# A macaron block on one core: GpSimd in place of VectorE writes the normalised rows of batches 1 to 3 (counted from 0)

## The chip, the core and the metric

The kernel runs on one core of a Trainium2 chip. The core has five engines with programs of their own that meet only at semaphores: TensorE (PE in the rows; PEld is its weight load), VectorE (DVE), ScalarE (ACT), GpSimd (POOL) and SyncE (SP, which here issues DMAs). The metric is the device time of one execution in microseconds; the profiler records one execution, and its span runs from the first to the last instruction.

## The reference, cut to what matters

The input is 2048 tokens of 128 features. A mixture of eight experts (capacity 320 each), causal attention with 16 heads of 64, and the same mixture again are added to it, each behind a layer norm without weights:

```python
def _layernorm(x, axis=-1, eps=1e-05):
    return (x - mean) / jnp.sqrt(var + eps)

x = x + 0.5 * ffn(_layernorm(x), ...)      # experts, first time
x = x + attn(_layernorm(x), Wq, ..., Wo)   # q, k, v = tanh(states @ W + b); 4 batches of 512 tokens
x = x + 0.5 * ffn(_layernorm(x), ...)      # experts, second time
```

The change is in the layer norm ahead of attention.

## The kernel before

The order of work is written out by hand for each engine, in one function per engine. Attention goes over 4 batches (b = 0 to 3) of 512 tokens and, in each, over 8 pairs of heads (r = 0 to 7). One pair is one *step* of every engine; the work of a pair is spread over four steps, and pair i = 8b + r is the one whose projections run in step (b, r).

In a step TensorE computes K and Q of pair i (`kq`, line 872), the scores of pair i-1 (`scores`, lines 895 and 902, three chunks), then the context of the first head of pair i-2 (`context`, lines 934 to 936), V of pair i (line 882), the transposition of the finished context of pair i-3 (line 674, from `cn`), and the context of the second head of pair i-2. ScalarE takes tanh and the exponentials; P, the unnormalised softmax of a pair (tile `Pf`, or `Wf` for odd pairs), is an fp32 tile that is split for the matmuls into two fp16 parts, `Ph` (high) and `Pl` (low).

- VectorE casts the high part of chunk 0 and of chunk 1 (`p_high`, line 1411), and between and behind them divides the context of the two heads by the sums (`normalise`: `rden` line 1421, `cn` line 1425). Then it subtracts for the low part of chunks 1 and 2 (`p_low`, line 1416).
- GpSimd subtracts for the low part of V (`v_low`, tile `Vl`) and, when the high part of chunk 0 is there, for the low part of chunk 0 (`p_low`); both are line 417.

The second-head context waits for the `cn` of the first head. A first-head context waits for all low parts of its pair: `Vl`, GpSimd's `Pl` and VectorE's two `Pl`.

Before a batch can enter the projections its rows are normalised, in four tiles of 128 rows (tile `xa`), and transposed on TensorE into a bank (`norm_x`); ScalarE copies the bank to `XH` and VectorE takes the low part `XL`. Three tables give the steps in which this is done for batches 1, 2 and 3: `X_STATS` (mean and variance), `X_APPLY` ((0, 3), (1, 1) and (2, 1): scale and rows) and `X_TURN` ((0, 5), (1, 2) and (2, 2): transposition, ahead of that step's scores). For batch 1 there are thus two steps from rows to transposition; for batches 2 and 3 it is the next step. `norm_next` does VectorE's part at the head of its step, ahead of `p_high`; there `x_apply` runs three small operations for the reciprocal deviation (`ln_scale`, lines 1088 to 1090) and then the rows:

```python
def ln_apply(dst, first_tile, tiles, done, each=False, wide=P):
    for t in range(tiles):
        row = X[:, first_tile + t, :]
        last = dve.tensor_scalar(dst[:, t, 0:wide], row[:, 0:wide], row[:, MEAN:RSTD], row[:, RSTD:ROW],
                                 ALU.subtract, ALU.mult)
```

TensorE's `norm_x` waits for each tile of `xa` by itself.

Of the kernel before, what the change touches and what calls it, by code (L numbers as in the profile page):

```python
# [33 lines left out]
ALU = mybir.AluOpType  # L34
# [6 lines left out]
GT = 4  # L41
# [4 lines left out]
NUM, WT, MEAN, RSTD, ROW = P, P + 1, P + 2, P + 3, P + 4  # L46
# [20 lines left out]
X_STATS, X_APPLY, X_TURN = {(0, 1): 1, (1, 0): 2, (2, 0): 3}, {(0, 3): 1, (1, 1): 2, (2, 1): 3}, {(0, 5): 1, (1, 2): 2, (2, 2): 3}  # L67

X_NORM, B_NORM = (NS, NS + 1, NS + 2, NS + 4), (NS + 3, NS + 5, NS + 6, NS + 7)
# [3 lines left out]
SHADOW = NPAIR - 1 - GT  # L73

B1_COL, WROW_COL, BO_COL, GW_COL, B2_COL, ROWS = 0, 32, 56, 57, 65, 73
LAST = P - 1
# [18 lines left out]
def macaron(nc, x_d, wq, bq, wk, bk, wv, bv, wo, bo, gate_w, w1, b1, w2, b2, out):  # L95
    ctx = ExitStack()
    with ctx:
        def sb(name, shape, dt):
            return ctx.enter_context(nc.sbuf_tensor(name, shape, dt))
# [4 lines left out]
        def sem(name):  # L104
            return ctx.enter_context(nc.semaphore(name))
# [12 lines left out]
        X = sb("X", [P, NT, ROW], F32)  # L118
        XN = sb("XN", [P, NT, P], F32)
        xa = sb("xa", [P, GT, P], F32)  # L120
# [110 lines left out]
        S = {n: sem(n) for n in names}  # L231
# [114 lines left out]
        def _(pool):  # L346
# [29 lines left out]
            def inv_std(n, k0, tiles):  # L376

                a = slice(k0, k0 + tiles)
                pool.wait_ge(S["var_ready"], n + 1)
                pool.tensor_tensor(r0[:, a], ve[:, a], mhalf[:, a], ALU.pow).then_inc(S["rs_pow"], 1)  # L380
# [38 lines left out]
            def v_low(i, u):  # L419
                pool.wait_ge(S["v_hi"], i + 1)  # L420
                low(Vl[u][:], Tv[u][:].rearrange("p (t h d) -> p t h d", t=GT, h=2), Vh[u][:, :, :, 0:HD], S["v_lo"])

            def p_low(s, u):
                pool.wait_ge(S["p_hi"], 2 * s + 1)
                low(Pl[u][:, :, 0:GN], Pf[u][:, :, 0:GN], Ph[u][:, :, 0:GN], S["p_lo_p"])

            def step(b, r, score=True, between=None, behind=None):
                i, u = NPAIR * b + r, r % 2
                if score:
                    v_low(i - 1, 1 - u)  # L430
                if between:
                    between()
                if score:
                    p_low(i - 1, 1 - u)
                if behind:
                    behind()

            def x_inv_std(g):
                inv_std(X_NORM[g], 0, GT)

            def batch_inv_std(b):
                inv_std(B_NORM[b], 0, GT)

# [3 lines left out]
            def dispatch_tile(b, t):  # L447
                if t == 0:
                    pool.wait_ge(S["idx_ready"], NS + b + 1)
                at = GT * b + t  # L450
                pool.indirect_dma_start(disp[1], bass.IndirectOffsetOnAxis(ap=idx[:, at:at + 1], axis=0),
                                        X[:, at, :], None).then_inc(S["scattered"], 16)

            for r in range(NPAIR):
                step(0, r, score=r > 0, between=(lambda: x_inv_std(X_STATS[0, r])) if (0, r) in X_STATS else None)
            pool.wait_ge(S["slots_empty"], 32)
            for r in range(NPAIR):
                step(1, r, between=(lambda: batch_inv_std(0)) if r == 4 else (lambda: x_inv_std(2)) if r == 0 else None)

            for b in range(2, NG):  # L460
                for r in range(NPAIR):
                    early = (lambda: x_inv_std(X_STATS[b, r])) if (b, r) in X_STATS else None
                    step(b, r, between=(lambda: batch_inv_std(b - 1)) if r == 4 else early,
                         behind=(lambda: dispatch_tile(b - 2, r - SHADOW - 1)) if r > SHADOW else None)
            step(NG, 0)
            batch_inv_std(NG - 1)
            for e in range(2):
                pool.wait_ge(xe_in[e], 32)
# [596 lines left out]
        def _(dve):  # L1065
# [17 lines left out]
            def ln_scale(n, first_tile, k0, tiles):  # L1083

                s = Steps(dve, S["scale_step"], 3 * n, 3)
                dve.wait_ge(S["rs_pow"], n + 1)
                a = slice(k0, k0 + tiles)
                s.done(dve.tensor_tensor(ra[:, a], r0[:, a], r0[:, a], ALU.mult))
                s.done(dve.scalar_tensor_tensor(rb[:, a], ra[:, a], -0.5, ve[:, a], ALU.mult, ALU.mult))
                s.done(dve.scalar_tensor_tensor(X[:, first_tile:first_tile + tiles, RSTD], rb[:, a], 1.5, r0[:, a], ALU.add, ALU.mult))  # L1090
                s.end()
# [6 lines that stand above are left out]
                    if each:  # L1098
                        last.then_inc(done, 1)
                if not each:  # L1100
                    last.then_inc(done, 1)
# [288 lines left out]
            def x_apply(g):  # L1390

                ln_scale(X_NORM[g], GT * g, 0, GT)
                if g:
                    dve.wait_ge(S["xa_ps"], g)
                ln_apply(xa, GT * g, GT, S["xa_ready"], each=True, wide=LAST)

            def x_low(g):
# [3 lines left out]

            x_stats(0)
            x_apply(0)
            x_low(0)

            def p_high(s, u, c):
                at = scored(s, u, c)[0]
                dve.wait_ge(S["exp_done"], 3 * s + c + 1)
                if s >= 2:
                    dve.wait_ge(S["ctx_ps"], 2 * (s - 2) + 2)  # L1410
                dve.tensor_copy(Ph[u][:, :, at], Pf[u][:, :, at]).then_inc(S["p_hi_last" if c == 2 else "p_hi"], 1)  # L1411

            def p_low(s, u, c):
                at = scored(s, u, c)[0]
                dve.wait_ge(*((S["p_hi_last"], s + 1) if c == 2 else (S["p_hi"], 2 * s + c + 1)))
                dve.tensor_tensor(Pl[u][:, :, at], Pf[u][:, :, at], Ph[u][:, :, at], ALU.subtract).then_inc(S["p_lo_v"], 1)  # L1416

            def normalise(c, u, h, bank=cx):
                heads = bank[:, 0:GT * (HD + 1)].rearrange("p (t d) -> p t d", d=HD + 1)
                dve.wait_ge(S["ctx_ps"], 2 * c + h + 1)  # L1420
                dve.reciprocal(rden[h][:], heads[:, :, HD]).then_inc(S["rden_ready"], 1)
                if h == 0 and not (isinstance(c, int) and c < 2):
                    dve.wait_ge(S["ct_ps"], c - 1)
                dve.wait_ge(S["rden_ready"], 2 * c + h + 1)
                dve.tensor_tensor(cn[u][:, :, HD * h:HD * h + HD], heads[:, :, 0:HD],  # L1425
                                  rden[h][:].unsqueeze(2).broadcast_to([P, GT, HD]), ALU.mult).then_inc(S["ctxn"], 1)

            def step(b, r, score=True, mix=True, between=None):
                i, u = NPAIR * b + r, r % 2
                if between:  # L1430
                    between()
                if score:
                    p_high(i - 1, 1 - u, 0)
                if mix:
                    normalise(i - 2, u, 0)
                if score:
                    p_high(i - 1, 1 - u, 1)
                if mix:
                    normalise(i - 2, u, 1)
                if score:  # L1440
                    p_low(i - 1, 1 - u, 1)
                    if i - 1 not in LOADED:
                        p_high(i - 1, 1 - u, 2)
                    p_low(i - 1, 1 - u, 2)
# [16 lines left out]
            def norm_next(b, r):  # L1461

                if (b, r) in X_STATS:
                    x_stats(X_STATS[b, r])
                if (b, r) in X_APPLY:
                    x_apply(X_APPLY[b, r])
                if (b, r) in X_TURN:
                    x_low(X_TURN[b, r])
# [8 lines left out]
            for b in range(1, NG):  # L1477
                for r in range(NPAIR):
# [13 lines left out]
                    between = {4: add_and_measure}  # L1492
# [50 lines left out]
```

## Time and profile before

| | us |
|---|---|
| median of 3 runs (432.76 to 434.9) | 432.78 |
| the profiled execution | 435.66 |
| span of its trace | 433.9 |
| TensorE busy in the span | 393.4 |
| VectorE busy | 310.7 |
| ScalarE busy | 262.2 |
| GpSimd busy | 203.9 |

Times in the rows are from the start of the span. What lies outside the span is 435.66 - 433.9 = 1.76 us. An engine's busy share is a mean over stages with different limits.

### The profile page before, as it was taken

The numbers are of one execution on the slowest core, as the hardware profiler recorded it, in microseconds if no ns is written. First come the engines' busy times: TensorE is split into PE (matmuls) and PEld (weight loads), VectorE is DVE, ScalarE is ACT, GpSimd is POOL, SyncE is SP. The second block draws the span as 40 slices with busy tenths as digits, with TensorE's granted clock in tenths as the row PEclk, the third lists the DMA queues.
The fourth block names the chain that finished last, engine by engine and source line by source line (L and its number), as shares of the span: only waits on it lengthen the run. The fifth ranks groups of instructions, "written<-read, shape, count | busy, mean of one in ns | idle before, by whom it ended". The sixth has DMA issues, their size and how long they took to land.

```text
span 433.9 us, 11254 instructions
## 1 busy us (share of the span) xinstructions
PE 393.4 (91%) x4538; PEld 298.0 (69%) x4538; DVE 310.7 (72%) x828; ACT 262.2 (60%) x416; POOL 203.9 (47%) x172
## 2 busy tenths in 40 slices
PE   1889799688999999999999999999998989799992
PEld 0856577446788877688887687888686875557671
DVE  7787777628978897399888499877589797544321
ACT  5803554138888887588897388888387761134450
POOL 5485144346344563265463167645157560431456
PEclk9999999959999999999999999999999999989997
DMA  7953742126000000000000000000000010116521
GB/s 246 372 203 85 212 125 94 38 80 241 2 3 2 4 2 2 2 26 3 2 2 4 0 27 14 10 8 2 2 27 8 14 40 2 44 56 178 184 91 38
DMA packets 26252, 27.03 MB, mean 62 GB/s; under 512 B 2768, under 2 KB 21663, under 8 KB 25928
## 3 DMA queue, kind: packets, MB, share of 16 engines
q1 hardware_dynamic: 23766, 22.02, 16.2%
q0 software_dynamic: 2304, 4.25, 3.0%
q8 instruction: 36, 0.59, 0.5%
q14 instruction: 16, 0.13, 0.1%
q10 hardware_dynamic: 130, 0.04, 0.0%
HBM read 18.30 MB, written 9.58 MB: 64 GB/s over the span
## 4 chain that ended last, share of the span: by engine, by line
PE 73%; DVE 16%; issue 4%; ACT 2%; DMA 2%; POOL 1%; POOLq 0%; DVEq 0%; SPq 0%; ACTq 0%
PE sc L902 10%; PE pj L872 8%; PE sc L744 7%; PE pj L753 6%; DVE Pl L1416 5%; PE tT L951 5%; PE cx L934 5%; PE cx L936 4%; PE cx L935 4%; PE pj L882 4%; PE tT L674 4%; DVE Ph L1411 3%; PE pj L902 2%; PE pj L951 2%; PE sc L895 2%
## 5 line engine op out<-in xcount | busy, mean ns | idle before, releaser
L902 PE MATMUL sc<-Tq,Tk 64*128 64x128 f32 (+2 forms) x640 | 78.6, 345 | 0.0
L934 PE MATMUL cx<-Vh,Ph 128*128 128x65 f16 x630 | 64.8, 196 | 6.5 <-DVE cn L1425 3.0
L902 PEld LDWEIGHTS sc<-Tq,Tk 64*128 64x128 f32 x640 | 62.3, 187 | 11.6
L934 PEld LDWEIGHTS cx<-Vh,Ph 128*128 128x128 f16 x630 | 57.7, 98 | 12.6 <-DVE cn L1425 5.2
L935 PE MATMUL cx<-Vl,Ph 128*128 128x64 f16 x630 | 64.5, 194 | 0.0
L936 PE MATMUL cx<-Vh,Pl 128*128 128x65 f16 x630 | 64.3, 194 | 0.0
L1411 DVE CAST Ph<-Pf 128x1024 f16<-128x1024 f32 (+1 forms) x42 | 47.3, 1126 | 16.5 <-ACT Pf L598 16.5
L935 PEld LDWEIGHTS cx<-Vl,Ph 128*128 128x128 f16 x630 | 58.1, 99 | 0.6 <-issue 0.3
L936 PEld LDWEIGHTS cx<-Vh,Pl 128*128 128x128 f16 x630 | 58.3, 98 | 0.0
L511 ACT ACTIVATE hT<-sc,RT 128x320 f32<-128x320 f32 x64 | 33.7, 527 | 31.8 <-PE sc L744 31.2
L417 POOL TENSOR_TENSOR Vl<-Tv,Vh 128x512 f16<-128x512 f32 x16 | 19.4, 1214 | 59.6 <-ACT Vh L590 59.6
L417 POOL TENSOR_TENSOR Pl<-Pf,Ph 128x1024 f16<-128x1024 f32 x16 | 34.1, 2133 | 21.0 <-DVE Ph L1411 21.0
L417 POOL TENSOR_TENSOR Pl<-Wf,Ph 128x1024 f16<-128x1024 f32 x16 | 35.7, 2232 | 13.3 <-DVE Ph L1411 13.3
L598 ACT ACTIVATE Wf<-sc,pshift 128x1024 f32<-128x1024 f32 x32 | 35.7, 1115 | 9.8 <-PE sc L902 7.1
L598 ACT ACTIVATE Pf<-sc,pshift 128x1024 f32<-128x1024 f32 x32 | 35.5, 1114 | 7.9 <-PE sc L902 5.3
L744 PE MATMUL sc<-xeT,W 128*128 128x320 f32 x128 | 37.2, 434 | 3.1 <-issue 2.3
L1411 DVE CAST Ph<-Wf 128x1024 f16<-128x1024 f32 (+1 forms) x37 | 35.5, 959 | 5.3 <-ACT Wf L598 5.3
L902 PE MATMUL pj<-Tq,Tk 64*128 64x128 f32 x256 | 38.8, 272 | 0.0
L417 POOL TENSOR_TENSOR Vl<-Wf,Vh 128x512 f16<-128x512 f32 x16 | 21.4, 1338 | 34.9 <-ACT Vh L590 34.8
L753 PE MATMUL pj<-hT,W 128*128 128x320 f32 x128 | 36.8, 433 | 0.0
L576 ACT ACTIVATE Tk<-pj,am 128x512 f32<-128x512 f32 x32 | 22.0, 687 | 22.2 <-PE pj L872 22.2
L902 PEld LDWEIGHTS pj<-Tq,Tk 64*128 64x128 f32 x256 | 33.5, 188 | 0.0
(254 smaller groups left out, 1009.5 us busy)
## 6 DMA issues: line engine op xcount, KB each, us to landing
W<-in_L_ffn_w SPq DMA_DIRECT2D x32, 256.0 KB, 3.0
disp<-empty SPq DMA_DIRECT2D x2, 1320.0 KB, 7.8
XE<-disp SPq DMA_DIRECT2D x18, 132.0 KB, 2.4
X<-xmid SPq DMA_DIRECT2D x4, 256.0 KB, 3.2
out<-X SPq DMA_DIRECT2D x4, 256.0 KB, 2.3
XR<-disp SPq DMA_DIRECT2D x18, 33.0 KB, 2.2
X<-in_L_attn_states SPq DMA_DIRECT2D x2, 256.0 KB, 3.2
X<-in_L_attn_states SPq DMA_DIRECT2D x1, 512.0 KB, 5.2
```

The costliest lines, as they stand in the source:

```text
L417: pool.tensor_tensor(dst, src, hi, ALU.subtract).then_inc(done, 1)
L511: act.activation(hT[e % 2][:, ft, :], hbank[ft][:, 0:CAP], ACT.Relu, bias=RT[:, B1_COL + k:B1_COL + k + 1]).then_inc(S["h_ready"], 1)
L598: act.activation(Pf[u][:, :, at], source, ACT.Exp, scale=0.125, bias=pshift[:]).then_inc(S["exp_done"], 1)
L744: mm(hbank[ft][:, 0:CAP], W1[e % 2][:, P * ft:P * ft + P], xeT[e % 2][:], start=True, stop=True).then_inc(S["h_ps"], 1)
L753: last = mm((pj0, pj1)[e % 2][:, 0:CAP], W2[e % 2][:, ft, :], hT[e % 2][:, ft, :], start=ft == 0, stop=ft == FT - 1)
L872: last = mm(ps[:], wpart(w, wl, r), (XL if xl else XH)[:, bass.ds(GN * b, GN)], start=t == 0, stop=t == 2)
L902: m = mm(score_bank(h, c)[:, o + x:o + y], Tk[u][half(h), q:q + P], Tq[u][half(h), q + x:q + y], start=False, stop=last and (c, h) != (2, 0))
L934: mm(bank[:, o:o + HD + 1], Ph[u][:, h, a:a + P], Vh[u][:, kt, h, :], start=kt == 0, stop=False)
L935: mm(bank[:, o:o + HD], Ph[u][:, h, a:a + P], Vl[u][:, kt, h, :], start=False, stop=False)
L936: last = mm(bank[:, o:o + HD + 1], Pl[u][:, h, a:a + P], Vh[u][:, kt, h, :], start=False, stop=kt == qt)
L951: last = mm(ps[:], Wf[:, 3072 + P * r:3072 + P * r + P], CT[:, r, :], start=r == 0, stop=r == NPAIR - 1)
L1411: dve.tensor_copy(Ph[u][:, :, at], Pf[u][:, :, at]).then_inc(S["p_hi_last" if c == 2 else "p_hi"], 1)
```

## The change

`x_apply` of VectorE now ends behind `ln_scale` for batches 1 to 3; the four row operations of each batch are issued by GpSimd, as the last thing of its step, behind `p_low`. GpSimd waits for the last operation of `ln_scale` (`scale_step`) and for the transposition that last read `xa` (`xa_ps`). Batch 0 stays on VectorE.

```diff
+            def x_apply(g):
+
+                pool.wait_ge(S["scale_step"], 3 * X_NORM[g] + 3)
+                pool.wait_ge(S["xa_ps"], g)
+                for t in range(GT):
+                    row = X[:, GT * g + t, :]
+                    pool.tensor_scalar(xa[:, t, 0:LAST], row[:, 0:LAST], row[:, MEAN:RSTD], row[:, RSTD:ROW],
+                                       ALU.subtract, ALU.mult).then_inc(S["xa_ready"], 1)
+
+            def apply_next(b, r):
+                if (b, r) in X_APPLY:
+                    x_apply(X_APPLY[b, r])
+
...
             for r in range(NPAIR):
-                step(1, r, between=(lambda: batch_inv_std(0)) if r == 4 else (lambda: x_inv_std(2)) if r == 0 else None)
+                step(1, r, between=(lambda: batch_inv_std(0)) if r == 4 else (lambda: x_inv_std(2)) if r == 0 else None,
+                     behind=lambda: apply_next(1, r))
...
                 ln_scale(X_NORM[g], GT * g, 0, GT)
                 if g:
-                    dve.wait_ge(S["xa_ps"], g)
+                    return
                 ln_apply(xa, GT * g, GT, S["xa_ready"], each=True, wide=LAST)
```

VectorE's rows of the program around the head of step (1, 1), before the change; `ra`, `rb` and `X` are `ln_scale`, and `Ph<-Pf` are the casts of chunks 0 and 1:

```order
L1416 TENSOR_TENSOR Pl<-Wf,Ph 128x2x256 [waits p_hi_last]
L1088 TENSOR_TENSOR ra<-r 128x4 [waits rs_pow]
L1089 SCALAR_TENSOR_TENSOR rb<-ra,ve 128x4 [waits scale_step]
L1090 SCALAR_TENSOR_TENSOR X<-rb,r 128x4 [waits scale_step]
L1096 TENSOR_SCALAR xa<-X 128x127 [waits xa_ps,scale_step]
L1096 TENSOR_SCALAR xa<-X 128x127 x3
L1411 CAST Ph<-Pf 128x2x512 [waits ctx_ps,exp_done]
L1421 RECIPROCAL rden<-cx 128x4 [waits ctx_ps]
L1425 TENSOR_TENSOR cn<-cx,rden 128x4x64 [waits rden_ready,ct_ps]
L1411 CAST Ph<-Pf 128x2x512 [waits ctx_ps,exp_done]
```

The same place of VectorE's program with the change (its line numbers are 15 higher):

```order
L1431 TENSOR_TENSOR Pl<-Wf,Ph 128x2x256 [waits p_hi_last]
L1103 TENSOR_TENSOR ra<-r 128x4 [waits rs_pow]
L1104 SCALAR_TENSOR_TENSOR rb<-ra,ve 128x4 [waits scale_step]
L1105 SCALAR_TENSOR_TENSOR X<-rb,r 128x4 [waits scale_step]
L1426 CAST Ph<-Pf 128x2x512 [waits ctx_ps,exp_done,scale_step]
L1436 RECIPROCAL rden<-cx 128x4 [waits ctx_ps]
L1440 TENSOR_TENSOR cn<-cx,rden 128x4x64 [waits rden_ready,ct_ps]
L1426 CAST Ph<-Pf 128x2x512 [waits ctx_ps,exp_done]
```

The four row operations are gone between the scale and the cast of chunk 0. GpSimd's rows from step (1, 0) to the head of step (1, 2), with the change:

```order
L380 TENSOR_TENSOR r<-ve,mhalf 128x4 [waits var_ready]
L417 TENSOR_TENSOR Pl<-Wf,Ph 128x2x512 [waits p_hi]
L417 TENSOR_TENSOR Vl<-Tv,Vh 128x512 [waits v_hi]
L417 TENSOR_TENSOR Pl<-Pf,Ph 128x2x512 [waits p_hi]
L447 TENSOR_SCALAR xa<-X 128x127 [waits xa_ps,scale_step]
L447 TENSOR_SCALAR xa<-X 128x127 x3
L417 TENSOR_TENSOR Vl<-Wf,Vh 128x512 [waits v_hi]
L417 TENSOR_TENSOR Pl<-Wf,Ph 128x2x512 [waits p_hi]
```

The two rows of line 447 are new; the rest stands as before. The same four operations come behind `p_low` in steps (0, 3) and (2, 1).

## Rows read from the trace of the kernel before

**Rows 1.** Page: busy time of each engine, share of the span and instructions.

```profile
PE 393.4 (91%) x4538; PEld 298.0 (69%) x4538; DVE 310.7 (72%) x828; ACT 262.2 (60%) x416; POOL 203.9 (47%) x172
```

**Rows 2.** Busy time by stretch, from one first-head context to the next.

```profile
core 0: us, PE busy (x) PEld busy (x) DVE busy (x) ACT busy (x) POOL busy (x), PEclk, DMA share, GB/s
113.55:121.42 7.87, 7.41 (x120) 5.94 (x119) 7.80 (x13) 6.73 (x10) 3.27 (x2) 1.00 0.01 2
129.08:136.25 7.17, 7.17 (x120) 5.96 (x121) 5.58 (x10) 5.83 (x8) 3.57 (x2) 1.00 0.01 2
157.69:166.11 8.42, 7.85 (x126) 6.45 (x125) 7.63 (x16) 6.84 (x10) 3.29 (x2) 1.00 0.01 2
224.30:232.72 8.42, 7.85 (x126) 6.45 (x125) 7.62 (x16) 6.84 (x10) 3.27 (x2) 1.00 0.01 2
```

**Rows 3.** Timeline of TensorE: start, us, instruction, idle before and its releaser.

```profile
121.42 0.19 PE L934 MATMUL cx<-Vh,Ph 128*128 128x65 f16 x1 [0.41 <-DVE Pl L1416]
...
159.28 0.61 PE L674 MATMUL tT<-identf,cn 128*128 128x128 f32 x4
160.46 0.20 PE L934 MATMUL cx<-Vh,Ph 128*128 128x65 f16 x1 [0.57 <-DVE cn L1425]
...
162.67 0.60 PE L674 MATMUL tT<-identf,xa 128*128 128x128 f32 x4
163.11 0.50 PE L895 MATMUL sc<-maskn,identb 128*128 128x128 bf16 x6
```

**Rows 4.** Timeline of VectorE, steps (0, 3) and (1, 1).

```profile
115.65 2.30 DVE L1411 CAST Ph<-Pf 128x1024 f16<-128x1024 f32 x1
...
118.42 2.75 DVE L1416 TENSOR_TENSOR Pl<-Pf,Ph 128x1024 f16<-128x1024 f32 x2
...
158.06 1.11 DVE L1096 TENSOR_SCALAR xa<-X 128x127 f32<-128x127 f32 x4
159.09 0.69 DVE L1411 CAST Ph<-Pf 128x1024 f16<-128x1024 f32 x1
...
160.31 2.23 DVE L1411 CAST Ph<-Pf 128x1024 f16<-128x1024 f32 x1
...
163.01 1.82 DVE L1416 TENSOR_TENSOR Pl<-Pf,Ph 128x1024 f16<-128x1024 f32 x2
```

**Rows 5.** Timeline of GpSimd, the same steps.

```profile
115.26 2.14 POOL L417 TENSOR_TENSOR Pl<-Pf,Ph 128x1024 f16<-128x1024 f32 x1 [2.04 <-DVE Ph L1411]
119.49 1.13 POOL L417 TENSOR_TENSOR Vl<-Wf,Vh 128x512 f16<-128x512 f32 x1 [2.09 <-ACT Vh L590]
...
159.86 2.13 POOL L417 TENSOR_TENSOR Pl<-Pf,Ph 128x1024 f16<-128x1024 f32 x1 [2.25 <-DVE Ph L1411]
164.65 1.15 POOL L417 TENSOR_TENSOR Vl<-Wf,Vh 128x512 f16<-128x512 f32 x1 [2.66 <-ACT Vh L590]
```

**Rows 6.** Timeline of VectorE and of GpSimd, where VectorE starts first.

```profile
152.26 0.69 DVE L1411 CAST Ph<-Wf 128x1024 f16<-128x1024 f32 x1
...
152.38 2.56 POOL L417 TENSOR_TENSOR Pl<-Wf,Ph 128x1024 f16<-128x1024 f32 x1
```

**Rows 7.** Timeline of GpSimd: durations of its operations by size.

```profile
1.86 0.29 POOL L356 TENSOR_SCALAR_AFFINE_SELECT identf<-identf 128x128 f32<-128x128 f32 x1 [0.24 <-POOL lower L353]
2.11 0.29 POOL L356 TENSOR_SCALAR_AFFINE_SELECT identb<-identb 128x128 bf16<-128x128 bf16 x1
...
98.23 1.11 POOL L417 TENSOR_TENSOR Vl<-Tv,Vh 128x512 f16<-128x512 f32 x1 [5.22 <-ACT Vh L590]
99.45 1.04 POOL L380 TENSOR_TENSOR r<-ve,mhalf 128x4 f32<-128x4 f32 x1
100.48 2.12 POOL L417 TENSOR_TENSOR Pl<-Pf,Ph 128x1024 f16<-128x1024 f32 x1
```

**Rows 8.** Timeline of ScalarE: exponentials of chunk 0, and the high part of V.

```profile
112.36 1.11 ACT L598 ACTIVATE Pf<-sc,pshift 128x1024 f32<-128x1024 f32 x1 [0.34 <-PE sc L902]
...
156.51 1.11 ACT L598 ACTIVATE Pf<-sc,pshift 128x1024 f32<-128x1024 f32 x1 [0.34 <-PE sc L902]
...
163.94 0.63 ACT L590 ACTIVATE Vh<-Wf 128x512 f16<-128x512 f32 x1
```

More of the change, by code:

```diff
@@ L454, in _ @@
             for r in range(NPAIR):
-                step(0, r, score=r > 0, between=(lambda: x_inv_std(X_STATS[0, r])) if (0, r) in X_STATS else None)
+                step(0, r, score=r > 0, between=(lambda: x_inv_std(X_STATS[0, r])) if (0, r) in X_STATS else None,
+                     behind=lambda: apply_next(0, r))
             pool.wait_ge(S["slots_empty"], 32)
             for r in range(NPAIR):
-                step(1, r, between=(lambda: batch_inv_std(0)) if r == 4 else (lambda: x_inv_std(2)) if r == 0 else None)
+                step(1, r, between=(lambda: batch_inv_std(0)) if r == 4 else (lambda: x_inv_std(2)) if r == 0 else None,
+                     behind=lambda: apply_next(1, r))
             for b in range(2, NG):
@@ L463, in _ @@
                     step(b, r, between=(lambda: batch_inv_std(b - 1)) if r == 4 else early,
-                         behind=(lambda: dispatch_tile(b - 2, r - SHADOW - 1)) if r > SHADOW else None)
+                         behind=(lambda: dispatch_tile(b - 2, r - SHADOW - 1)) if r > SHADOW else (lambda: apply_next(b, r)))
             step(NG, 0)
```

## Prediction

> **What bounds the kernel now.** First the busy shares: TensorE is busy for 91% of the span, VectorE for 72%, GpSimd for 47% [rows 1]. Such means hide stages, so the second view is the busy time by stretch, from one first-head context to the next [rows 2]. The reader should compare its rows: an undisturbed step takes 7.17 us, all of it TensorE. Step (0, 3), from 113.55, takes 7.87, which is 0.70 more. The steps from (1, 1) to (1, 2) and from (2, 1) to (2, 2) take 8.42 each; 0.44 of that is the transposition of the new batch (162.67 to 163.11 in [rows 3]), so 8.42 - 7.17 - 0.44 = 0.81 is left in each. These three places, which I call A, B and C, are where the row operations stand, and 0.70 + 2 x 0.81 = 2.32 us is all that the change can give back.
>
> The third view says what the excess is. At B the second-head context starts at 160.46, after 0.57 us of idle ended by VectorE's `cn` [rows 3]. The transposition ahead of it started at 159.28 and takes 0.44 like the other one, so the context could have started at 159.72: 0.74 us of the 0.81. `cn` is late because VectorE did the rows first, from 158.06 to 159.09 [rows 4]. At A TensorE idles for 0.41 us at 121.42, ended by the low part of P on VectorE. So VectorE is on the path in these places, and in the steps between them it is not.
>
> The fourth view is the two timelines side by side [rows 4, 5]. VectorE's cast of chunk 1 takes 2.23 us at 160.31, where a cast of the same size takes 0.69 at 159.09. GpSimd's subtraction ran from 159.86 to 161.99; the cast ends at 162.54, 0.55 behind it. At A it is the same: GpSimd to 117.40, the cast to 117.95. The cast stands still while GpSimd works. The pair of low parts on VectorE takes 1.82 us at 163.01 but 2.75 at 118.42, where GpSimd's `Vl` came in at 119.49. The other way round, a cast that started first at 152.26 made GpSimd's subtraction 2.56 us long instead of 2.13 [rows 5, 6].
>
> **What the change removes.** Twelve operations of VectorE, four in each place; they advance it by 159.09 - 158.06 = 1.03 us a place [rows 4]. The cast of chunk 0 can take that time: its exponentials ended at 156.51 + 1.11 = 157.62 at B and at 113.47 at A [rows 8]. At B `cn` of the first head is then ready ahead of 159.72 and the 0.74 us of TensorE is free. The three operations of the scale stay where they are.
>
> **What it adds: the price of a row operation on GpSimd.** The trace has none. From below: the select over 128 x 128 also has one input, and two of them start 2.11 - 1.86 = 0.25 us apart [rows 7]. From above: the subtractions take 1.11 for 512 and 2.12 for 1024 elements, so 1.97 ns an element and 0.10 fixed, and 0.35 for 127. The row operation has one streamed input, but must also fetch two numbers for each partition; I take 0.33, so 1.32 us for four, and keep 0.25 and 0.35.
>
> The Trainium skill ("GPSIMD Engine Reference", section 4.1, Engine selection) puts one-input elementwise work on GpSimd at roughly line rate. At the 1.2 GHz that it gives, 127 elements would be an estimate of 0.11 us each, and the sum below would be a gain of about 1.9 us; the select's 0.25 speaks against it.
>
> **What these operations hold up.** GpSimd's low part starts 159.86 - 159.09 = 0.77 behind the cast of chunk 0 and takes 2.13 [rows 4, 5]. With the cast at 158.06 it ends at 160.96. The four rows follow at once, as the subtraction followed the small power at 100.48 without a gap [rows 7], and end at 162.28. Four things come of it.
>
> 1. TensorE's new transposition would be due at 162.67 - 0.74 = 161.93. It waits for the last tile until 162.28; with 0.07 for the signal (`cn` ended at 160.39 ahead of 160.46) and 0.11 for that tile, the scores start at 162.46 in place of 163.11. That is 0.65 us ahead.
> 2. The cast of chunk 1 has waited since about 159.3. If GpSimd goes on without letting go, it ends 0.55 behind the rows, at 162.83 (before: 162.54). So VectorE, freed of 1.03 us, is 0.29 later from here.
> 3. Its low parts start 163.01 - 162.54 = 0.47 behind the cast, at 163.30. Meanwhile the earlier scores have moved ScalarE's high part of V, and GpSimd's `Vl` behind it, from 164.65 to about 164.0 [rows 5, 8]. That is now in the middle of VectorE's pair, which then takes 2.75 us, as at A, and ends at 166.05.
> 4. The first-head context of the next step starts 121.42 - 121.17 = 0.25 behind the pair, at 166.30, in place of 166.11. What was won ahead of the scores is lost here, and 0.19 more.
>
> With p for one row operation the loss at B is 4p - 1.13; C is the same, since its stretch has the same numbers [rows 2]. At A the cast of chunk 0 starts at about 113.5, the low part ends at 116.40, the rows at 117.72, the cast of chunk 1 at 118.27 instead of 117.95: a loss of 4p - 1.00 = 0.32, which the low parts carry to the context at 121.42. The transposition there is two steps away, so nobody waits for the rows themselves.
>
> Queued behind the rows on GpSimd is only `Vl` of the next pair; it is asked for at 119.49 and 164.0, behind the rows' end, so the rows do not delay it.
>
> **The sum.** 0.32 + 2 x 0.19 = 0.70 us of loss. On the profiled execution, 435.66, that is 436.4; the median of the runs was 432.78, so the prediction is 433.5. With p = 0.25 it is a gain of 0.26 (432.5), with 0.35 a loss of 0.94 (433.7). Between the places and behind C TensorE is the bound, so a shift is handed on to the end unchanged.
>
> **Rivals.**
>
> *The waiting cast goes first, then the rows run together.* The cast has waited for 1.6 us when the low part ends; nothing in the rows shows GpSimd starting its next operation against a waiting VectorE. Then the cast ends at 161.51, the rows at 162.83, the scores start at 163.01 (0.10 ahead), the low parts run from 162.83 to 164.65 and `Vl` comes only behind them. At A the context is up to 0.70 ahead. Gain 0.9 (431.9); with p = 0.25, 1.5 (431.2).
>
> *Every operation takes its turn in order of arrival.* Then the cast comes first, and then rows and low parts alternate at B: rows to 161.84 and 162.17, VectorE's first low part (1.1 us) to 163.3, a row to 163.6, the second low part (0.6) to 164.2, and the last row ends at 164.55. The scores start at 164.73, 1.62 late, twice; A gains 0.70. Loss 2.5 us: 435.3. For it speaks that both engines are seen to wait for whoever started earlier [rows 4 to 6]; against it, that neighbouring selects overlap (0.29 long, 0.25 apart [rows 7]), so that GpSimd may never be found idle between two rows. It decides against the change from the point where VectorE's first low part gets in between two of the last three rows. The Trainium skill ("SBUF — State Buffer", Who interferes with whom) has this as its rule: whichever of the two engines issues first gets the shared port pair for a whole instruction, and the other blocks. The two waits just named agree with that.
>
> *The operation is dearer on GpSimd.* By the formulas above the loss is 12p - 3.26 in all: nothing at 0.27, 2.16 us at 0.45. The power over only 4 elements takes 1.04 us [rows 7], so size alone does not set a price there; at 1.04 for each the loss would be 9.2 us (442.0). I think a price over 0.45 unlikely for a subtraction and a multiplication, but not out of reach.
>
> *The change does nothing.* VectorE's rows moved into time in which it would have stood behind GpSimd anyway, and the two effects cancel: 432.8.
>
> **How the numbers follow.** What a measurement here can tell from no change is about 0.5%, or 2.16 us. Forecast, with p up to 0.45: 0.45. Cast first: 0.18, of which 0.05 reach past 0.5% with all three places freed. Order of arrival: 0.13, two thirds of it past 0.5%. Dearer operation: 0.16. Nothing: 0.08. So faster 0.06, same 0.70, slower 0.24. The range goes from the cheap end of the first rival to the order of arrival: 431.3 to 435.5. Left out are the dear operation's upper part and a full 2.32 of gain.
>
> **What would show it.** In the changed trace: four operations on GpSimd right behind its low part at A, B and C, 0.25 to 0.35 apart; the second-head context at B with no idle ahead of it; the cast of chunk 1 ending about 0.55 behind the last row; scores some 0.65 ahead at B, and the next first-head context with an idle ahead of it that ends with VectorE's `Pl`. If the cast runs between the low part and the first row, it is the first rival; if low parts stand between rows and TensorE idles ahead of the transposition of `xa`, the second. Rows over 0.45 apart would make the prediction wrong on the slow side.

## The result, and the profile after

| | before | changed |
|---|---|---|
| median, us (6 runs each) | 432.77 | 443.28 |
| lowest to highest, us | 432.32 to 434.9 | 440.83 to 446.62 |
| profiled execution, us | 435.66 | 446.22 |
| span of its trace, us | 433.9 | 444.5 |

The ratio is 1.0225 (95% interval 1.0183 to 1.0267): 2.2% slower, clear of the spread of the runs (whether by more than 2% the interval leaves open), where 433.5 and a range from 431.3 to 435.5 stood in the prediction. The runs of the changed kernel lie in two groups, 440.8 to 441.1 with a mean granted clock of 0.970 to 0.981, and 445.4 to 446.6 with 0.962 to 0.965; the profile is one of the second group, so the sums from its trace below hold for that execution.

The page of the changed kernel, busy time and granted clock, answers to [rows 1]:

```profile
PE 400.1 (90%) x4538; PEld 302.5 (68%) x4538; DVE 307.8 (69%) x816; ACT 262.4 (59%) x416; POOL 219.9 (49%) x184
...
PEclk9999999869999997999998999999999998969998
```

VectorE is 2.9 us less busy and GpSimd 16.0 us more, for twelve operations. The clock has new dents in the middle of the span, where [rows 2] show 1.00.

Where the time went is read best from the start of each step's scores on TensorE (the first matmul with `maskn`), after minus before. Step (4, 0) is the one behind the last batch. Only differences along the row count; the first column is what the stretch ahead of A brought along, and the clock of that stretch (86 to 98 us) lies between 0.57 and 1.00 in the profiles of this case, whatever the kernel:

| start of scores in step | (0, 3) | (0, 5) | (0, 7) | (1, 1) | (1, 2) | (1, 3) | (2, 1) | (2, 2) | (2, 3) | (4, 0) |
|---|---|---|---|---|---|---|---|---|---|---|
| changed, us | -0.62 | -1.31 | +0.09 | +0.08 | +3.29 | +5.68 | +5.66 | +8.79 | +10.39 | +10.43 |

So A first gives 0.69 and then takes 1.40; B takes 3.21 and then 2.39 more; C takes 3.13 and 1.60; behind C nothing moves. In all 11.0 us of loss: 0.70 at A, 5.60 at B, 4.73 at C.

The same as busy times by stretch (changed kernel; columns as in [rows 2]). The third line is step (1, 1) to (1, 2), where [rows 2] have 8.42 us, the fourth is a part of it behind the wait, and the last is (2, 1) to (2, 2):

```profile
112.92:120.10 7.18, 7.18 (x121) 5.98 (x119) 5.30 (x9) 6.35 (x9) 6.38 (x5) 1.00 0.00 0
120.10:128.65 8.55, 7.68 (x125) 6.47 (x124) 7.95 (x9) 7.68 (x11) 6.06 (x4) 1.00 0.01 2
...
157.77:171.72 13.95, 11.23 (x124) 8.53 (x122) 7.22 (x12) 6.95 (x10) 8.55 (x7) 0.76 0.00 1
166.60:171.60 5.00, 5.00 (x37) 4.20 (x34) 1.38 (x2) 2.23 (x3) 1.26 (x2) 0.52 0.00 0
229.97:243.04 13.07, 10.05 (x124) 7.82 (x123) 7.24 (x12) 6.95 (x10) 8.80 (x7) 0.87 0.01 1
```

The first line is A, now an undisturbed step of 7.18; its bill comes in the next two steps, in which TensorE twice waits for VectorE's low parts:

```profile
128.65 0.19 PE L949 MATMUL cx<-Vh,Ph 128*128 128x65 f16 x1 [0.87 <-DVE Pl L1431]
...
136.28 0.19 PE L949 MATMUL cx<-Vh,Ph 128*128 128x65 f16 x1 [0.41 <-DVE Pl L1431]
```

Between 166.60 and 171.60 the granted clock is 0.52, the lower of its two levels (1.2 GHz), right behind a wait of TensorE. What it waited for is in its timeline at B (start, us, instruction, idle before and its releaser):

```profile
162.44 0.30 PE L689 MATMUL tT<-identf,xa 128*128 128x128 f32 x1 [0.26 <-POOL xa L447]
164.54 0.47 PE L689 MATMUL tT<-identf,xa 128*128 128x128 f32 x1 [1.80 <-POOL xa L447]
165.34 0.48 PE L689 MATMUL tT<-identf,xa 128*128 128x128 f32 x1 [0.33 <-POOL xa L447]
166.13 0.47 PE L689 MATMUL tT<-identf,xa 128*128 128x128 f32 x1 [0.32 <-POOL xa L447]
```

The four transpositions that stood together at 162.67 [rows 3] are strung out over 3.7 us, each behind its row operation. GpSimd's timeline at A, then at B, answers to [rows 5]:

```profile
113.71 2.14 POOL L417 TENSOR_TENSOR Pl<-Pf,Ph 128x1024 f16<-128x1024 f32 x1 [1.11 <-DVE Ph L1426]
115.84 5.61 POOL L447 TENSOR_SCALAR xa<-X 128x127 f32<-128x127 f32 x4
121.41 1.13 POOL L417 TENSOR_TENSOR Vl<-Wf,Vh 128x512 f16<-128x512 f32 x1
122.50 2.13 POOL L417 TENSOR_TENSOR Pl<-Wf,Ph 128x1024 f16<-128x1024 f32 x1
...
158.91 2.14 POOL L417 TENSOR_TENSOR Pl<-Pf,Ph 128x1024 f16<-128x1024 f32 x1 [1.22 <-DVE Ph L1426]
161.02 5.06 POOL L447 TENSOR_SCALAR xa<-X 128x127 f32<-128x127 f32 x4
167.84 1.12 POOL L417 TENSOR_TENSOR Vl<-Wf,Vh 128x512 f16<-128x512 f32 x1 [1.76 <-ACT Vh L605]
```

Four rows take 5.06 and 5.61 us. One row operation by itself, from the view of the tile `xa` (duration in ns: least, median, most):

```profile
L447 POOL TENSOR_SCALAR xa<-X x12: 812/1266/2202, 115.8 to 237.5; 128x127 f32<-128x127 f32 x12
L1111 DVE TENSOR_SCALAR xa<-X x4: 339/344/376, 86.5 to 87.3; 128x127 f32<-128x127 f32 x4
```

The least, 0.81, agrees with the distance of the last two transpositions at B (0.79), which were each waiting for a row while VectorE stood still; the longer ones lie beside work of VectorE. VectorE's timeline in the same places, to be read against [rows 4]:

```profile
114.60 1.80 DVE L1426 CAST Ph<-Pf 128x1024 f16<-128x1024 f32 x1
...
116.87 1.81 DVE L1431 TENSOR_TENSOR Pl<-Pf,Ph 128x1024 f16<-128x1024 f32 x2
...
121.84 3.34 DVE L1426 CAST Ph<-Wf 128x1024 f16<-128x1024 f32 x1
...
159.52 2.08 DVE L1426 CAST Ph<-Pf 128x1024 f16<-128x1024 f32 x1
...
162.06 1.82 DVE L1431 TENSOR_TENSOR Pl<-Pf,Ph 128x1024 f16<-128x1024 f32 x2
```

At B the cast ends at 161.60, again 0.55 behind the low part, although the rows followed the low part without a gap: the waiting cast went first. The pair of low parts then takes its undisturbed 1.82 us (162.06 to 163.88), in the middle of the rows. So it is GpSimd that steps aside: 4 x 0.81 = 3.24 of the 5.06 is its own work, and the other 1.82 is time in which VectorE's cast and low parts went on. That it is as long as VectorE's pair is chance, as a part of it lies behind the cast.

### The profile page after: what moved, and what is told of

Read it like the earlier page. It is cut to its first block, busy times and chain, and to the rows that moved or that the text cites. A ratio compares the mean times of both kernels' runs of the same rounds, so it can differ in the third digit from the quotient of the medians.

```text
span 444.5 us, 11254 instructions
## 1 busy us (share of the span) xinstructions
PE 400.1 (90%) x4538; PEld 302.5 (68%) x4538; DVE 307.8 (69%) x816; ACT 262.4 (59%) x416; POOL 219.9 (49%) x184
## 4 chain that ended last, share of the span: by engine, by line
PE 72%; DVE 12%; issue 6%; POOL 6%; ACT 3%; POOLq 0%; DVEq 0%; ACTq 0%
PE sc L917 11%; PE pj L887 7%; PE sc L759 7%; PE pj L768 7%; PE tT L966 5%; PE cx L949 5%; DVE Pl L1431 4%; PE cx L951 4%; PE cx L950 4%; PE pj L897 3%; PE tT L689 3%; DVE Ph L1426 3%; PE pj L917 2%; POOL xa L447 2%; PE sc L910 2%
## 5 line engine op out<-in xcount | busy, mean ns | idle before, releaser
L917 PE MATMUL sc<-Tq,Tk 64*128 64x128 f32 (+2 forms) x640 | 82.1, 356 | 0.0
L917 PEld LDWEIGHTS sc<-Tq,Tk 64*128 64x128 f32 x640 | 65.1, 194 | 12.1 <-issue 1.0
L1426 DVE CAST Ph<-Pf 128x1024 f16<-128x1024 f32 (+1 forms) x42 | 46.0, 1094 | 15.8 <-ACT Pf L613 15.6
L917 PE MATMUL pj<-Tq,Tk 64*128 64x128 f32 x256 | 40.4, 280 | 0.0
L917 PEld LDWEIGHTS pj<-Tq,Tk 64*128 64x128 f32 x256 | 35.1, 196 | 0.0
```

The costliest lines, as they stand in the source:

```text
L917: m = mm(score_bank(h, c)[:, o + x:o + y], Tk[u][half(h), q:q + P], Tq[u][half(h), q + x:q + y], start=False, stop=last and (c, h) != (2, 0))
```

## The experiments

Theory: a row operation costs 0.81 us on GpSimd and gives way to VectorE, so the rows are 3 us late for a transposition in the next step, and TensorE's clock falls behind that wait. The rivals were that the harm comes from the work on GpSimd wherever it stands, that the clock has no part in it, and that the price is something else than the operation. Differences of step starts are taken within each trace from (0, 3) on, as above.

### Batch 1 alone

```diff
-                if (b, r) in X_APPLY:
+                if X_APPLY.get((b, r)) == 1:
                     x_apply(X_APPLY[b, r])        # GpSimd
...
-                if g:
+                if g == 1:
                     return                        # VectorE
+                if g:
+                    dve.wait_ge(S["xa_ps"], g)
```

> Only batch 1 has its rows on GpSimd; batches 2 and 3 have them on VectorE again. The trace of the changed kernel puts 11.0 us of loss, counted from step (0, 3): 0.7 at A, 5.6 at B and 4.7 at C. Theory 1 (the rows are dear on GpSimd, and the harm is TensorE's wait for them at B and C, with what its clock loses there): about 0.7 us slower than before, 433 to 434, and the two levels of the changed kernel's times (441 and 446) are gone. Rival (the harm comes from GpSimd's row operations as such, wherever they stand, by holding VectorE or what is queued behind): a third of the whole, 3.5 us slower, about 436.

Measured: 433.41 against 433.17, ratio 0.9996 (0.9976 to 1.0016). The trace takes 0.39 at A and nothing after it. The rows on GpSimd are little harm in themselves; the rival's 436 is out.

### TensorE kept at work while it waits

```diff
                 if g:
                     pe.wait_ge(S["x_lo"], g)
+                    if g >= 2:
+                        keep_busy(16, tT)
```

> The changed kernel with 16 matmuls of 512 columns, whose results nobody reads, ahead of the transposition of batches 2 and 3, so that TensorE works while it waits for the rows. Theory 1 (part of the loss is the clock, granted at 0.6 in the stretch behind B): the granted clock stays at 1.00 behind B and C, the runs come out at one level, at or a little under the lower one, 440 to 441, and the wait itself, 3.2 us a place, remains. Rival (all of the loss is the wait, and the two levels come from somewhere else): the levels of 441 and 446 remain, or the extra matmuls cost time of their own, 442 to 447.

Measured: 440.8 (437.98 to 442.4), ratio 1.0154 (1.010 to 1.0209). The runs did not come to one level, so that part of the expectation missed. Why they spread is not shown. In the trace the steps say what was asked: B takes 3.14 and C 3.13, and nothing is added behind either, where the changed kernel added 2.39 and 1.60. The stretches from (1, 1) to (1, 2), and from (2, 1) on:

```profile
157.91:169.41 11.50, 11.29 (x141) 7.99 (x139) 6.63 (x12) 6.95 (x10) 8.30 (x6) 1.00 0.01 1
229.68:239.13 9.45, 9.25 (x95) 5.96 (x92) 4.79 (x7) 5.01 (x8) 7.41 (x6) 1.00 0.01 2
```

The clock stays at 1.00. The extra matmuls cost nothing of their own, as TensorE still stands idle for 0.21 us ahead of the last transposition at B, until its row is there. The wait is worth 3.1 us a place, the clock behind it 4.0 of the 11.0 us of the profiled execution.

### Two constants in place of the statistics; half the columns

```diff
-                    pool.tensor_scalar(xa[:, t, 0:LAST], row[:, 0:LAST], row[:, MEAN:RSTD], row[:, RSTD:ROW],
+                    pool.tensor_scalar(xa[:, t, 0:LAST], row[:, 0:LAST], 0.5, 1.5,                              # e3
+                    pool.tensor_scalar(xa[:, t, 0:HD], row[:, 0:HD], row[:, MEAN:RSTD], row[:, RSTD:ROW],       # e4
```

> The rows on GpSimd subtract and multiply by two constants in place of each row's mean and deviation, so the rows are not normalised for batches 1 to 3; all else as in the changed kernel. Theory 1 (the price of 0.80 us for one row operation is mostly the fetching of two numbers per partition): 0.25 to 0.35 us for one, and a total near that of the kernel before, 432 to 434. Rival (it is the subtraction and multiplication over 127 elements): 0.75 to 0.80 for one and a total as changed, 440 to 446.

> Each row operation on GpSimd covers 64 of 127 columns; the other columns keep what batch 0 left there. Theory 1 (a fixed price of an instruction with two numbers per partition): 0.70 us or more for one where VectorE does not interfere. Rival (price by element): 0.40 to 0.50 for one. The total follows: near 440 by theory 1, 434 to 437 by the rival.

The first kernel leaves out the mean and the deviation of batches 1 to 3, the second half of the columns; they serve for the price alone. Measured, the tile `xa` with constants, then with 64 columns:

```profile
L447 POOL TENSOR_SCALAR xa<-X x12: 659/922/1697, 115.8 to 233.6; 128x127 f32<-128x127 f32 x12
```

```profile
L447 POOL TENSOR_SCALAR xa<-X x12: 573/798/2136, 114.2 to 232.5; 128x64 f32<-128x64 f32 x12
```

No theory of either pair had the price right. By the least durations, the two numbers per partition cost 0.81 - 0.66 = 0.15 us; an element costs (812 - 573) / 63 = 3.8 ns, twice the 1.97 of the subtraction of two tensors [rows 7]; and 0.18 is left as a fixed part. The totals, 439.31 and 440.23 in one run each, are still far over the kernel before: even with 0.57 us for one row, four take 4.26 when VectorE comes in between. The clock's part varies: with constants, B and C both take 2.18, and 1.62 follows behind B but nothing behind C. When it falls isn't settled by these runs.

### Rows ahead of the low part of P

```diff
                 if between:
                     between()
+                if (b, r) in X_APPLY:
+                    x_apply(X_APPLY[b, r])
                 if score:
                     p_low(i - 1, 1 - u)
...
             def apply_next(b, r):
-                if (b, r) in X_APPLY:
-                    x_apply(X_APPLY[b, r])
+                pass
```

> GpSimd writes the rows ahead of its low part of P in steps (0, 3), (1, 1) and (2, 1), in place of behind it; they can then start when the scale is done (157.9 at B) and not behind 2.1 us of subtraction (161.0). Theory 1 (the harm is the lateness of rows that cost 0.81 each and step aside for VectorE): at B the rows end near 162, TensorE waits 0.5 us or less, its clock stays up, and the loss of 11 us goes to between +1 and -2 against the kernel before: 431 to 434. Rival (GpSimd has too much work in these steps, wherever the rows stand; its low part of P, now late by 3 to 4 us, holds the next context): 436 or more, with TensorE waiting for Pl of GpSimd.

Measured: 434.15 against 433.85, ratio 1.001 (0.9988 to 1.0031). In the trace A gives 0.17 and B and C take 0.93 and 0.92, with no loss behind them. TensorE at B:

```profile
158.98 0.49 PE L690 MATMUL tT<-identf,xa 128*128 128x128 f32 x3
160.93 0.33 PE L690 MATMUL tT<-identf,xa 128*128 128x128 f32 x1 [1.45 <-POOL xa L449]
```

With the rows done two microseconds earlier on GpSimd, the loss at B shrinks from 3.21 to 0.93. The last tile is still waited for, 1.45 us where 0.5 or less was expected, since the rows take 5.68 us here. The late low part, now behind the rows, does hold VectorE (3.75 us for its pair at A), yet that is small. So the greater part of the harm is lateness.

### One step earlier

```diff
-X_STATS, X_APPLY, X_TURN = {(0, 1): 1, (1, 0): 2, (2, 0): 3}, {(0, 3): 1, (1, 1): 2, (2, 1): 3}, {...}
+X_STATS, X_APPLY, X_TURN = {(0, 1): 1, (0, 7): 2, (1, 7): 3}, {(0, 3): 1, (1, 0): 2, (2, 0): 3}, {...}
```

GpSimd's small power for the deviation moves with the table. The first kernel has the rows on GpSimd, the second, its control, on VectorE.

> The changed kernel with the statistics and the rows of batches 2 and 3 one step earlier, at (0, 7) and (1, 0), and (1, 7) and (2, 0); the transpositions stay at (1, 2) and (2, 2), two steps behind the rows. Theory 1 (lateness of the rows): nobody waits for the rows, no drop of the clock, each place behaves as A in the kernel with batch 1 alone, +0.4 us: 433 to 434.5. Rival (the length of the rows in GpSimd's queue, 5 us, holds Vl and the next low part and through them VectorE and the contexts, dearer where steps are full): 435 to 438.

> The kernel before with the same earlier statistics and rows of batches 2 and 3, all on VectorE: it shows what the move of the table alone does. Theory 1: VectorE is on the path wherever it does rows, so 0.7 to 0.8 us a place remains and the time is that of the kernel before, 432.5 to 433.5. Rival (the excess of 0.81 at B and C came from rows and transposition in neighbouring steps): 1 to 1.6 us faster, 431.2 to 432.

Measured: 432.54, ratio 0.9978 (0.9948 to 1.0007), and 435.37, ratio 1.0032 (1.0008 to 1.0056), against 433.85. The first is a little under the 433 to 434.5 expected, but not clear of the kernel before. Nobody waits for the rows any more, and the 11 us are gone: in the trace the first gives 0.69 at A, takes 0.53 and 0.92 ahead of (1, 1) and (2, 1), and gives 0.74 twice at (1, 2) and (2, 2), which is the 0.74 that the prediction found at B and C. The control pays 1.16 ahead of (1, 1) and 1.56 ahead of (2, 1) and gives 0.74 back behind each: moving the table alone makes the kernel a little slower, against both expectations. At equal tables GpSimd is ahead by about 0.5%.

What is different at A from the changed kernel, where 0.69 was given and 1.40 taken? GpSimd and VectorE in step (0, 4) of the early kernel:

```profile
119.67 1.12 POOL L417 TENSOR_TENSOR Vl<-Wf,Vh 128x512 f16<-128x512 f32 x1
120.75 2.58 POOL L417 TENSOR_TENSOR Pl<-Wf,Ph 128x1024 f16<-128x1024 f32 x1
```

```profile
120.09 1.25 DVE L1426 CAST Ph<-Wf 128x1024 f16<-128x1024 f32 x1
```

The rows made `Vl` late, so the low part of P follows it without a gap while a cast of VectorE waits. Here the cast got in between (1.25 us, and the low part is 2.58 long). In the changed kernel it did not, with the same distances: it waited for both (3.34 us, from 121.84), and so did VectorE's low parts behind it, for which TensorE waited 0.87 us. In the kernel with batch 1 alone it waited too (3.33 us). Which of the two happens isn't settled by these runs.

### Two wide operations in place of four

```diff
+                wide = lambda c: X[:, tiles, c:c + 1].broadcast_to([P, GT, LAST])
+                pool.tensor_tensor(xa[:, :, 0:LAST], X[:, tiles, 0:LAST], wide(MEAN), ALU.subtract).then_inc(S["xa_mid"], 1)
+                pool.wait_ge(S["xa_mid"], g)
+                pool.tensor_tensor(xa[:, :, 0:LAST], xa[:, :, 0:LAST], wide(RSTD), ALU.mult).then_inc(S["xa_ready"], GT)
```

> On GpSimd, behind the low part of P as in the change, each batch's four operations of 127 columns become two tensor-tensor operations over all four tiles (508 elements), one that subtracts the mean and one that multiplies, with the statistics broadcast along the columns. Theory 1 (the operation's form is dear on GpSimd: 0.81 for 127 elements, where a tensor-tensor takes 1.11 for 512): 1.1 us each, 2.2 us a batch instead of 5.1, VectorE now stands behind them as it stands behind the other subtractions, and about 435 to 437. Rival (rows cost what their elements cost in any form): 4 to 5 us a batch, 440 or more.

Measured: 437.55 against 433.85, ratio 1.0088 (1.0063 to 1.0113). The tile `xa`:

```profile
L447 POOL TENSOR_TENSOR xa<-X x3: 1486/1491/1494, 114.4 to 226.7; 128x508 f32<-128x508 f32 x3
L449 POOL TENSOR_TENSOR xa<-xa,X x3: 1835/1836/1837, 116.1 to 228.4; 128x508 f32<-128x508 f32 x3
```

3.3 us for the two, waits included, where four row operations take 5.1 to 5.6; the theory had 2.2, and its 435 to 437 was a little low. B and C take 1.89 each, and the clock holds. So the form matters, and the loss goes down with the time at which the last tile is there.

### Help from ScalarE for the early statistics

```diff
-LOADED = {NPAIR * b + r - 1 for b, r in ((0, 2), (0, 3), (0, 4), (1, 0), (1, 1), (1, 2), (1, 4), (1, 5), (1, 6), (2, 0), ...
+LOADED = {NPAIR * b + r - 1 for b, r in ((0, 2), (0, 3), (0, 4), (0, 7), (1, 0), (1, 1), (1, 2), (1, 4), (1, 5), (1, 6), (1, 7), (2, 0), ...
```

On top of the early tables: rows on GpSimd behind the low part (e9), on VectorE (e10), on GpSimd ahead of it (e11).

> As e6 (rows on GpSimd, two steps ahead of the transposition), and in steps (0, 7) and (1, 7), which now hold the statistics, ScalarE takes the last high part of P from VectorE. By the ledger of step starts, e6 gains 0.7 at A, loses 0.5 and 0.9 at the steps behind the statistics and gains 0.7 twice at (1, 2) and (2, 2). Theory 1 (the rows are free on GpSimd where nobody is near behind them, and what e6 loses is VectorE's statistics in a step in which it also casts the last chunk): the two losses go, and the whole is 1.4 to 2.2 us faster than the kernel before, ratio 0.995 to 0.997. Rival (5.5 us of rows in GpSimd's queue hold its next Vl and Pl and through them the contexts): no better than e6, ratio 0.998 or more.

> The control for e9: the same tables, the same help by ScalarE, but the rows of all batches on VectorE. Theory 1: VectorE's rows still cost 0.5 to 0.7 us a place, so it is near the kernel before, ratio 0.999 to 1.002, and 1 to 2 us behind e9. Rival (the help by ScalarE does it all): as fast as e9.

> As e9 with the rows ahead of GpSimd's low part of P. Theory 1: as fast as e9 within 0.3%, since in neither anyone waits for the rows, but the low part comes 3 to 4 us later and meets VectorE's pair of low parts, which then wait for it as in e5 at A (3.75 us instead of 1.82): 0 to 1 us slower than e9. Rival (the rows behind the low part delay the next Vl, those ahead of it do not): 0.5 to 1 us faster than e9.

Measured, against 433.49: e9 433.44, ratio 0.9994 (0.9968 to 1.002); e10 434.41, 1.0026 (1.001 to 1.0042); e11 434.2, 1.0018 (0.9993 to 1.0044). The trace of e9 gives 1.1 us, less than expected: one of the two losses behind the statistics is gone, the other halved, and 0.55 is taken at (1, 3). That is too little for its runs to show, and the total is the rival's, 0.998 or more. At (1, 3) its reason is seen too: the rows hold GpSimd's next `Vl` until 158.19 and `Pl` until 159.27, VectorE's pair of low parts beside them takes 4.17 us (3.08 in the early kernel), and the context waits for it:

```profile
160.32 4.17 DVE L1431 TENSOR_TENSOR Pl<-Pf,Ph 128x1024 f16<-128x1024 f32 x2
```

```profile
164.79 0.19 PE L949 MATMUL cx<-Vh,Ph 128*128 128x65 f16 x1 [0.50 <-DVE Pl L1431]
```

So rows that nobody waits for are cheap, but not wholly free. e10, which the theory put at 0.999 to 1.002, came out at 1.0026; e9 is ahead of this control by the medians, but their intervals overlap. e11 is not faster than e9, as theory 1 had it. No version here beats the kernel before beyond doubt; the early one with rows on GpSimd comes nearest.

## Why the prediction was wrong

**What bounds the kernel** held. A, B and C are where VectorE's rows were on the path. A and, without the lateness, B and C do give back 0.69 and 0.74 a place, of the 0.70 and 0.81 predicted as the most there is.

**The step that failed is the price of a row operation**, "I take 0.33". It measures 0.81. At B the four rows took 5.06 us where the sum had 1.32: of the 3.74 too much, 4 x (0.81 - 0.33) = 1.92 is the price, and 1.82 is GpSimd stepping aside, the step of the next paragraph. Both bounds were from other operations: the select over 128 elements (0.25) and the line through the subtractions (0.35 at 127) [rows 7]. The row operation costs 3.8 ns an element where they cost at most 2, and 0.15 for its two numbers. The rival that had the price right was the dear operation, at 0.16. Its formula, 12p - 3.26, gives 6.5 us at 0.81, against 7.0 that the three places take where the clock is kept up, but that nearness is luck: it puts 2.2 at A and 2.1 at each of B and C, where 0.7, 3.1 and 3.1 were measured, and it leads the loss at B and C over VectorE's low parts, which is not the way it went. The reason given for its low chance (a subtraction and a multiplication are thought cheap) had no row behind it, while the one row that spoke for the rival, 1.04 us for a power over 4 elements, was there.

**Who waits** failed too. The prediction had the cast of chunk 1 stand behind all four rows. It went ahead of them, and VectorE's low parts were not held either; GpSimd lost 1.82 us at B. The cast ahead of the rows is the first rival's first half. The rest is nearest to the second rival, order of arrival: low parts in the middle of the rows, TensorE idle ahead of the transposition of `xa`, scores late at B and C, a gain at A first. But VectorE's low parts did not wait for rows, as they do there. So the loss at B does not come by way of VectorE's `Pl`, but by the first item of the list: scores behind the last tile. With the rows' end at 161.02 + 5.06 = 166.08 and the predicted 0.18 after it they start at 166.26; measured 166.40.

The Trainium skill ("SBUF — State Buffer", Who interferes with whom) says that whoever issues first has the port pair for the whole instruction and the other blocks fully. The cast that goes ahead of the rows agrees. VectorE's pair does not: it began at 162.06, inside the first row (161.02 to about 162.4, as its transposition starts at 162.44), and took its usual 1.82; and the cast at 121.84 was passed by a low part that started at 122.50. The measurements decide.

**`Vl` behind the rows** was said not to be delayed. At A it was: the rows, 5.6 us long, hold it until 121.41, the low part of P follows it at once, and the waiting cast and VectorE's low parts come late. TensorE's waits of 0.87 and 0.41 us for these are most of the 1.40 taken there, twice what A had won.

**The clock** had no place in the prediction. In the profiled execution it cost 4.0 us of 11.0, at B behind a wait in which TensorE did three transpositions in 3.7 us.

The Trainium skill's caution in "Perfetto Trace Analysis" (Optimizing Scalar/DVE Operations), that moving work between VectorE and GpSimd might not help since they share a port, agrees with the sign here. What can be put to VectorE's work beside the rows is the 1.8 us by which they stretched at each of B and C, over half of the 3.1 lost there; that the port is the reason is not shown by a run of its own.

## What to carry to other kernels

The price of an operation on another engine is not bounded by the prices of other operations there, even of the same size; here 0.81 us stood against 0.25 for a select and 0.35 from the line through the subtractions. One run with that operation in a quiet place is worth more than any such line. When work moves to a slower engine, count the time from its inputs to its last consumer in the program, with what it loses beside the engine that it steps aside for: here 3 us of lateness at each of two places cost 6.3 us, and 10.3 with the clock, and one step earlier in the table the same operations cost next to nothing. And where TensorE would wait several microseconds, add what the clock takes behind the wait.

## What the runs showed of the hardware

- A tensor-scalar with two numbers per partition took 0.81 us for 128 x 127 on GpSimd, 0.66 with constants, 0.57 for 64 columns, and 0.34 on VectorE.
- Beside VectorE's casts and subtractions the same operation took up to 2.20 us in the changed kernel, while VectorE's pair of subtractions kept its 1.82; a tensor-tensor on GpSimd does hold VectorE (2.75 and 3.75 us for such a pair).
- Of a cast waiting while two tensor-tensors of GpSimd followed each other without a gap, both outcomes were seen: in between (1.25 us long) and behind both (3.34 us long).
- Behind a wait at B of 3.7 us with three transpositions in it the granted clock of TensorE was 0.52 for 5 us; with matmuls that nobody reads in the wait it stayed at 1.00.
